# Second product of the experts in three fp16 parts: hidden values and weights split into high and low halves in a two-layer decoder kernel

## The chip, the cores and the metric

One Trainium2 chip, one of its cores. The metric is the device time of one execution in microseconds. The engines are TensorE (PE; its weight loads are listed apart as PEld), VectorE (DVE), ScalarE (ACT), GpSimd (POOL) and SyncE (SP), which here only issues DMAs.

## What is computed

Two decoder layers on 2048 tokens (32 sequences of 64) of 128 features, each part followed by a layer norm: causal attention, cross attention and a ternary convolution FFN in layer 0; rotary attention, cross attention and a mixture of experts in layer 1. The change is in the last part. All eight experts are computed for every token and mixed by the gates:

```python
gates = jax.nn.softmax(x @ Wg + bg, axis=-1)
hmid = jax.nn.relu(jnp.einsum('bsh,ehd->bsed', x, W1) + b1)      # 8 experts, 128 -> 512
eout = jnp.einsum('bsed,edh->bseh', hmid, W2) + b2               # 512 -> 128
y = jnp.einsum('bse,bseh->bsh', gates, eout)
return x + y
```

## The kernel before

The tokens are cut into eight jobs of 256. A job first runs its fronts (`job_tensor`, `job_scalar`, `job_vector`, `job_gpsimd`, `job_sync`: everything up to the input x6 of the experts) and then its experts (`experts_tensor` and its four companions). Jobs of even and odd number form two streams with their own buffers and PSUM banks, so at any time two jobs are in their fronts and a third is in its experts.

Each of these is a generator that yields a planned time ahead of each piece of work. `in_time` merges the generators of an engine by these times, so the tables `START`, `STRETCH`, `EXPERTS_AFTER`, `UNIT`, `SETUP` and `WHEN` set the order of instructions on every engine and nothing else; when something runs is settled by semaphores. All engines run in order. `START` places the jobs, `WHEN` times `STRETCH` the steps of a front, `UNIT` the units of the experts, and `prepare(t)` with `SETUP` the preparation of the weights in the fronts of the first two jobs.

The experts of a job are 40 units: for each expert four blocks of 128 hidden features and one unit that spreads the expert's gate over the partitions (L1567). In a block, `up` makes three fp16 products of 128x256 (x and w1 are held as high and low halves, L1553 to L1555) in the bank pZ; ScalarE reads them with bias and relu into `hh` (`hidden`, L1641), which frees the bank for the next `up`; and `LAG` = 3 units later `down` multiplies w2 by `hh` in fp32 into pY (L1583). Where all four blocks of an expert are in, VectorE multiplies by the gate (ym, L1699) and GpSimd adds to acc (L1736). The last job has three banks for `up` and two for `down`, as the streams' banks are then free.

GpSimd otherwise computes rstd for the layer norms of the fronts (L1484), which VectorE's normalisation (L1296) waits for, and adds biases (L1490). The weights w1 come in eight pieces of 128x512 through four staging slots (`stage`): SP loads, ScalarE casts the high half (L576), GpSimd subtracts for the low half (L611). w2 is loaded straight to its fp32 place. A piece's load waits for the subtraction four pieces earlier. In a front, a step of the attention goes scores (TensorE), maximum and difference (L1213, L1221, VectorE), exp (L1048, ScalarE), transposition (L804, TensorE), high half (L1041, ScalarE), low half (L1228, VectorE), product with the values (L819, TensorE).

## Times and profile before

| | us |
|---|---|
| median of 3 runs | 744.08 |
| lowest and highest run | 737.91 and 745.43 |
| the profiled execution | 745.1 |
| its span | 743.3 |
| mean granted clock of TensorE | 0.902 |

The span is the time from the first to the last instruction in the profile. Busy times of an engine are unions: an instruction's duration covers its latency too, and independent instructions of one engine overlap at their edges. An fp32 product of 128x256 shows as two records.

### The profile page before, as it was taken

To read this page: it belongs to the slowest core of one execution; us is meant where nothing else is said; L and a number is where in the kernel's file an instruction comes from. 1 tells how busy PE (TensorE), PEld (TensorE's weight loads), DVE (VectorE), ACT (ScalarE), POOL (GpSimd) and SP (SyncE) were. 2 spreads that over 40 slices of the span, in tenths; PEclk is the share of its full clock that TensorE was granted. 3 is DMA by queue.
4 is the path that set the end of the run, shared out by engine and by line. 5 is a ranking of instruction groups with operands and counts; after the bars stand their busy time and mean duration, and the time that the engine had idled before them with its cause. 6 is when DMAs were issued, how large, how long until landed. Compare 5 with 4: busy or idle time off the path is not lost.

```text
span 743.3 us, 14436 instructions
## 1 busy us (share of the span) xinstructions
PE 618.1 (83%) x5234; PEld 410.1 (55%) x5234; DVE 527.1 (71%) x1429; ACT 397.6 (53%) x906; POOL 141.2 (19%) x193
## 2 busy tenths in 40 slices
PE   4445576869999899989999899989998999788696
PEld 2223243545666566655666566656665757465464
DVE  5465577856788778887888779788877887645411
ACT  3123333535666556655674567466756666446353
POOL 6022012030112102120203020302021111111212
PEclk9555687558999999999999999999999999999989
DMA  9200232111000301020001100120012000000000
GB/s 266 62 29 16 63 107 89 54 37 58 1 30 3 100 1 30 2 82 19 29 3 45 56 30 2 37 65 19 13 37 65 1 30 2 8 1 2 7 1 8
DMA packets 35945, 28.01 MB, mean 38 GB/s; under 512 B 3801, under 2 KB 32481, under 8 KB 35874
## 3 DMA queue, kind: packets, MB, share of 16 engines
q1 hardware_dynamic: 35154, 25.65, 11.5%
q10 hardware_dynamic: 720, 1.44, 0.8%
q8 instruction: 42, 0.69, 0.4%
q14 instruction: 29, 0.24, 0.1%
HBM read 19.73 MB, written 7.34 MB: 36 GB/s over the span
## 4 chain that ended last, share of the span: by engine, by line
PE 55%; DVE 17%; issue 13%; ACT 8%; POOL 4%; DMA 1%; SPq 0%; POOLq 0%; ACTq 0%; DVEq 0%
PE pY L1583 12%; PE pS L729 8%; PE pT L804 6%; PE pG L819 4%; PE pT L729 4%; PE pS L793 4%; PE pZ L1553 3%; DVE pt L1228 3%; PE pG L729 2%; PE pG L767 2%; PE pZ L1555 2%; PE pZ L1554 2%; DVE sx L1221 2%; ACT hh L1641 1%; POOL acc L1736 1%
## 5 line engine op out<-in xcount | busy, mean ns | idle before, releaser
L1583 PE MATMUL pY<-hh,w2e 128*128 128x256 f32 x480 | 151.8, 398 | 0.0
L1641 ACT ACTIVATE hh<-pZ,cols 128x256 f32<-128x256 f32 x235 | 111.3, 474 | 71.3 <-PE pZ L1555 70.9
L1736 POOL TENSOR_TENSOR acc<-acc,ym 128x256 f32<-128x256 f32 x64 | 47.0, 734 | 288.4 <-DVE ym L1699 288.4
L1213 DVE TENSOR_REDUCE mx<-pS 128x8 f32<-128x512 f32 x96 | 66.1, 688 | 38.8 <-PE pS L793 37.3
L1041 ACT CAST pt<-pT 128x512 f16<-128x512 f32 x96 | 56.1, 584 | 56.4 <-PE pT L804 55.7
L1228 DVE TENSOR_TENSOR pt<-pT,pt 128x512 f16<-128x512 f32 x96 | 65.8, 686 | 20.0 <-ACT pt L1041 19.2
L1583 PEld LDWEIGHTS pY<-hh,w2e 128*128 128x128 f32 x480 | 73.8, 192 | 9.7 <-issue 2.0
L1553 PE MATMUL pZ<-x6h,w1e 128*128 128x256 f16 x235 | 66.2, 282 | 10.6 <-ACT hh L1641 10.0
L1048 ACT ACTIVATE pr<-sx 128x512 f32<-128x512 f32 x96 | 60.3, 630 | 20.8 <-DVE sx L1221 20.1
L804 PE MATMUL pT<-consts,pr 128*128 128x128 f32 x384 | 69.0, 308 | 2.9 <-ACT pr L1048 2.8
L1484 POOL TENSOR_TENSOR rstd<-ve,half 128x2 f32<-128x2 f32 x40 | 28.1, 704 | 211.3 <-DVE ve L1289 211.3
L1221 DVE TENSOR_TENSOR sx<-pS,mx 128x512 f32<-128x512 f32 x96 | 66.1, 689 | 2.3
L1555 PE MATMUL pZ<-x6h,w1e 128*128 128x256 f16 x235 | 65.7, 280 | 0.0
L1554 PE MATMUL pZ<-x6h,w1e 128*128 128x256 f16 x235 | 65.5, 279 | 0.0
L819 PEld LDWEIGHTS pG<-vb,pt 128*64 128x64 f16 x1536 | 35.3, 118 | 45.7 <-DVE pt L1228 34.2
L819 PE MATMUL pG<-vb,pt 128*64 128x36 f16 (+1 forms) x1536 | 43.4, 188 | 19.7 <-DVE pt L1228 10.9
L804 PEld LDWEIGHTS pT<-consts,pr 128*128 128x128 f32 x384 | 47.4, 154 | 18.6 <-ACT pr L1048 9.3
L793 PE MATMUL pS<-ks,qs 128*64 128x256 f16 x384 | 42.7, 306 | 7.2 <-DVE qs L1200 5.3
L1699 DVE TENSOR_TENSOR ym<-pY,gB 128x256 f32<-128x256 f32 x60 | 25.3, 422 | 24.9 <-PE pY L1583 23.8
L729 PE MATMUL pS<-xT,wp 128*128 128x256 f32 x96 | 32.7, 439 | 10.9 <-DMA cT<-in_cT 6.3
L1296 DVE TENSOR_SCALAR x<-z,mv,rstd 128x128 f32<-128x128 f32 x80 | 28.5, 398 | 18.0 <-POOL rstd L1484 16.9
L1553 PEld LDWEIGHTS pZ<-x6h,w1e 128*128 128x128 f16 x235 | 23.1, 98 | 30.7 <-ACT hh L1641 18.2
(225 smaller groups left out, 1161.6 us busy)
## 6 DMA issues: line engine op xcount, KB each, us to landing
...
```

The costliest lines, as they stand in the source:

```text
L729: return nc.tensor.matmul(o, a, b, start=start, stop=stop)
L793: last = nc.tensor.matmul(S_[S * b:S * b + S, 256 * g:256 * g + 256], k.qs[:, 2 * half + g, lo:lo + S], k.ks[m][:, 2 * half + g, :, lo:lo ...
L804: last = nc.tensor.transpose(T_[:, p * P:(p + 1) * P], k.pr[:, s, n % 2, p * P:(p + 1) * P], ident)
L819: last = nc.tensor.matmul(G_[S * b:S * b + S, c:c + (2 - part) * VW], k.pt[:, s, n % 2, part, p * P + S * b:p * P + S * b + S], v, start=( ...
L1213: V.tensor_reduce(k.mx[:, s, n % 2, :], S_.rearrange("p (h s) -> p h s", s=S), AX_X, ALU.max).then_inc(k.shifted[s], 1)
L1221: V.tensor_tensor(k.sx[:, s, n % 2, :].rearrange("p (h s) -> p h s", s=S), S_.rearrange("p (h s) -> p h s", s=S), k.mx[:, s, n % 2, :, Non ...
L1228: V.tensor_tensor(k.pt[:, s, n % 2, 1, :], T_, k.pt[:, s, n % 2, 0, :], ALU.subtract).then_inc(k.probs_lo[s], 1)
L1553: nc.tensor.matmul(o, a[0], b[0], start=start, stop=False)
L1554: nc.tensor.matmul(o, a[0], b[1], start=False, stop=False)
L1555: return nc.tensor.matmul(o, a[1], b[0], start=False, stop=stop)
L1583: nc.tensor.matmul(down_bank(k, J, e), k.w2e[:, cols], k.hh[:, e % 2, j, :], start=(j == 0), stop=(j == EB - 1)).then_inc(k.down_b, 1)
L1641: nc.scalar.activation(k.hh[:, e % 2, j, :], up_bank(k, J, n), ACT.Relu, bias=k.cols[:, B1COL + b:B1COL + b + 1]).then_inc(k.up_read, 1)
```

## The change

Hidden values: `hidden` writes the relu in fp32 to a staging slot (`relu_out`, a slot of `stage`, four of them by block number); a new `hidden_hi` on ScalarE copies it to fp16 in `hh`; GpSimd subtracts the two for the low half. The slot is free again with that subtraction, so the relu of four blocks later waits for it. `down` makes three fp16 products and waits for the subtraction. Weights: w2 is kept in two fp16 halves and goes through the staging slots like w1, in turn with it, so there are sixteen pieces. All tables have new numbers.

```diff
-PIECES = EXPERTS * ED // 512
+PIECES = 2 * EXPERTS * ED // 512
...
-START = [21.2, 95.25, 169.3, 243.35, 317.4, 391.45, 465.5, 539.55]
-STRETCH = [1.35] * JOBS
+START = [30.8, 104.85, 178.8, 252.75, 326.7, 400.5, 474.35, 547.8]
+STRETCH = [1.35, 1.3481, 1.3481, 1.3481, 1.3472, 1.3472, 1.3423, 1.3463]
...
-SETUP = 1.473
+SETUP = 0.7962
...
-    k.w2e = sb("w2e", [P, EXPERTS * EB * P])
+    k.w2e = sb("w2e", [P, 2, EXPERTS * EB * P], F16)
...
-    k.hh = sb("hh", [P, 2, EB, ST])
+    k.hh = sb("hh", [P, 2, EB, 2, ST], F16)
...
+def relu_out(k, b):
+
+    return k.stage[:, b % SLOTS, 0:ST]
+
+
 def piece_views(k, piece):
 
-    cols = slice(piece * 512, (piece + 1) * 512)
-    return k.stage[:, piece % SLOTS], k.w1e[:, 0, cols], k.w1e[:, 1, cols]
+    cols = slice(piece // 2 * 512, (piece // 2 + 1) * 512)
+    w = (k.w1e, k.w2e)[piece % 2]
+    return k.stage[:, piece % SLOTS], w[:, 0, cols], w[:, 1, cols]
...
-        yield prepare(70.0 + 6.0 * piece)
+        yield prepare(70.0 + 4.0 * piece)
...
-        sp.dma_start(k.stage[:, piece % SLOTS], ins["w1e"][:, cols]).then_inc(k.expert_w_in[piece % SLOTS], 16)
-        sp.dma_start(k.w2e[:, cols], ins["w2e"][:, cols]).then_inc(k.w2_in, 16)
+        cols = slice(piece // 2 * 512, (piece // 2 + 1) * 512)
+        src = (ins["w1e"], ins["w2e"])[piece % 2]
+        sp.dma_start(k.stage[:, piece % SLOTS], src[:, cols]).then_inc(k.expert_w_in[piece % SLOTS], 16)
...
-        pe.wait_ge(k.up_read, UNITS * J.n + n + 1)
+        pe.wait_ge(k.hid_lo, BLOCKS * J.n + b + 1)
...
-        nc.tensor.matmul(down_bank(k, J, e), k.w2e[:, cols], k.hh[:, e % 2, j, :], start=(j == 0), stop=(j == EB - 1)
-                         ).then_inc(k.down_b, 1)
+        mm3(down_bank(k, J, e), (k.w2e[:, 0, cols], k.w2e[:, 1, cols]), (k.hh[:, e % 2, j, 0, :], k.hh[:, e % 2, j, 1, :]),
+            j == 0, j == EB - 1).then_inc(k.down_b, 1)
...
         act.wait_ge(k.up_done, UNITS * J.n + n + 1)
+        if BLOCKS * J.n + b >= SLOTS:
+            act.wait_ge(k.hid_lo, BLOCKS * J.n + b - SLOTS + 1)
+        nc.scalar.activation(relu_out(k, b), up_bank(k, J, n), ACT.Relu, bias=k.cols[:, B1COL + b:B1COL + b + 1]
+                             ).then_inc(k.up_read, 1)
+
+    def hidden_hi(n):
+
+        e, j = unit(n)
+        b = EB * e + j
+        act.wait_ge(k.up_read, UNITS * J.n + n + 1)
         if BLOCKS * J.n + b >= 2 * EB:
             act.wait_ge(k.down_b, BLOCKS * J.n + b - 2 * EB + 1)
-        nc.scalar.activation(k.hh[:, e % 2, j, :], up_bank(k, J, n), ACT.Relu, bias=k.cols[:, B1COL + b:B1COL + b + 1]
-                             ).then_inc(k.up_read, 1)
+        nc.scalar.copy(k.hh[:, e % 2, j, 0, :], relu_out(k, b)).then_inc(k.hid_hi, 1)
...
             hidden(n)
+            yield up_at(J, n, 1.1)
+            hidden_hi(n)
...
+    for n in range(UNITS + LAG + 1):
+        if is_block(n):
+            e, j = unit(n)
+            b = EB * e + j
+            yield up_at(J, n, 1.6)
+            pool.wait_ge(k.hid_hi, BLOCKS * J.n + b + 1)
+            Q.tensor_tensor(k.hh[:, e % 2, j, 1, :], relu_out(k, b), k.hh[:, e % 2, j, 0, :], ALU.subtract
+                            ).then_inc(k.hid_lo, 1)
```

Lines of the changed kernel stand 13 to 32 higher than those of the kernel before. Three places show what stands where.

ScalarE, in the experts of the fourth job, beside two attentions of the fronts. Before (L1641 is the relu, L1048 an exp, L1041 the high half of transposed probabilities, L1056 a copy of attention output):

```order
L1641 ACTIVATE hh<-pZ,cols 128x256
L1048 ACTIVATE pr<-sx 128x512
L1041 CAST pt<-pT 128x512
L1641 ACTIVATE hh<-pZ,cols 128x256
L1056 COPY olo<-pG 128x128
L1041 CAST pt<-pT 128x512
L1048 ACTIVATE pr<-sx 128x512
L1641 ACTIVATE hh<-pZ,cols 128x256
L1048 ACTIVATE pr<-sx 128x512
```

The same place in the change (L1653 is the relu, L1663 the new copy, L1061 the exp, L1054 the high half):

```order
L1653 ACTIVATE stage<-pZ,cols 128x256
L1061 ACTIVATE pr<-sx 128x512
L1663 CAST hh<-stage 128x256
L1054 CAST pt<-pT 128x512
L1069 COPY olo<-pG 128x128
L1653 ACTIVATE stage<-pZ,cols 128x256
L1663 CAST hh<-stage 128x256
L1054 CAST pt<-pT 128x512
L1061 ACTIVATE pr<-sx 128x512
L1653 ACTIVATE stage<-pZ,cols 128x256
L1663 CAST hh<-stage 128x256
L1061 ACTIVATE pr<-sx 128x512
```

The copy stands behind the exp in the first block, and right behind its relu, ahead of a high half and of an exp, in the other two.

GpSimd, near the end of an experts' phase. Before (L1484 is rstd of a layer norm of the fronts, L1736 the addition to acc, L1739 the first step of the last layer norm):

```order
L1484 TENSOR_TENSOR rstd<-ve,half 128x2
L1490 TENSOR_TENSOR xb<-x,rows 128x256
L1736 TENSOR_TENSOR acc<-acc,ym 128x256
L1484 TENSOR_TENSOR rstd<-ve,half 128x2
L1736 TENSOR_TENSOR acc<-acc,ym 128x256
L1739 TENSOR_SCALAR m_ve<-m_mv 128x2
```

In the change (L1759 is the new subtraction, L1497 rstd, L1768 the addition):

```order
L1759 TENSOR_TENSOR hh<-stage,hh 128x256
L1497 TENSOR_TENSOR rstd<-ve,half 128x2
L1759 TENSOR_TENSOR hh<-stage,hh 128x256
L1503 TENSOR_TENSOR xb<-x,rows 128x256
L1759 TENSOR_TENSOR hh<-stage,hh 128x256 x2
L1768 TENSOR_TENSOR acc<-acc,ym 128x256
L1497 TENSOR_TENSOR rstd<-ve,half 128x2
L1759 TENSOR_TENSOR hh<-stage,hh 128x256
L1768 TENSOR_TENSOR acc<-acc,ym 128x256
L1771 TENSOR_SCALAR m_ve<-m_mv 128x2
```

Each rstd now has subtractions ahead of it and behind it.

TensorE, in the tail (the experts of the last job). Before:

```order
L1553 MATMUL pZ<-x6h,w1e 128x256
L1554 MATMUL pZ<-x6h,w1e 128x256
L1555 MATMUL pZ<-x6h,w1e 128x256
L1553 MATMUL pS<-x6h,w1e 128x256
L1554 MATMUL pS<-x6h,w1e 128x256
L1555 MATMUL pS<-x6h,w1e 128x256
L1583 MATMUL pG<-hh,w2e 128x256
L1567 MATMUL pT<-gTh,sel 128x256
```

In the change (L1566 to L1568 are the three products of either layer, L1580 the gate):

```order
L1567 MATMUL pS<-x6h,w1e 128x256
L1568 MATMUL pS<-x6h,w1e 128x256
L1566 MATMUL pG<-hh,w2e 128x256
L1567 MATMUL pG<-hh,w2e 128x256
L1568 MATMUL pG<-hh,w2e 128x256
L1580 MATMUL pT<-gTh,sel 128x256
```

The order of `up` and `down` is the same; one fp32 product has become three fp16 ones.

## Rows read from the trace of the kernel before

**Rows 1.** Page, part 1: engine, busy us (share of the span), instructions.
```profile
PE 618.1 (83%) x5234; PEld 410.1 (55%) x5234; DVE 527.1 (71%) x1429; ACT 397.6 (53%) x906; POOL 141.2 (19%) x193
```

**Rows 2.** Page, part 2: TensorE's granted clock in tenths, 40 slices of 18.6 us.
```profile
PEclk9555687558999999999999999999999999999989
```

**Rows 3.** Page, part 4: the chain that ended last, by engine and by line.
```profile
PE 55%; DVE 17%; issue 13%; ACT 8%; POOL 4%; DMA 1%; SPq 0%; POOLq 0%; ACTq 0%; DVEq 0%
...
PE pY L1583 12%; PE pS L729 8%; PE pT L804 6%; PE pG L819 4%; PE pT L729 4%; PE pS L793 4%; PE pZ L1553 3%; DVE pt L1228 3%; PE pG L729 2%; PE pG L767 2%; PE pZ L1555 2%; PE pZ L1554 2%; DVE sx L1221 2%; ACT hh L1641 1%; POOL acc L1736 1%
```

**Rows 4.** Stretches: us, busy us of each engine (instructions), clock, DMA share, GB/s.
```profile
core 0: us, PE busy (x) PEld busy (x) DVE busy (x) ACT busy (x) POOL busy (x), PEclk, DMA share, GB/s
93.00:167.00 74.00, 52.18 (x408) 34.37 (x408) 53.91 (x140) 29.60 (x62) 15.44 (x17) 0.66 0.23 72
...
422.00:467.00 45.00, 42.47 (x438) 29.85 (x436) 37.67 (x90) 29.48 (x69) 7.22 (x10) 1.00 0.04 13
```

**Rows 5.** Pieces of the chain in order of time: start us, us, what.
```profile
427.94 0.43 PE pY L1583 x2
...
429.14 0.63 PE pY L1583 x2
...
430.34 0.11 PE pZ L1554
```

**Rows 6.** Groups by form: count, busy us, mean ns, idle before, releaser.
```profile
L611 POOL TENSOR_TENSOR w1e<-stage,w1e 128x512 f16<-128x512 f32 x8 | 9.2, 1154 | 55.6 <-ACT w1e L576 55.6
...
L576 ACT CAST w1e<-stage 128x512 f16<-128x512 f32 x8 | 5.0, 619 | 0.0
...
L1000 ACT CAST x6h<-pG 128x256 f16<-128x256 f32 x8 | 3.0, 372 | 16.8 <-PE pG L767 16.8
```

**Rows 7.** Timeline of ScalarE in the tail: start us, us, instruction.
```profile
720.07 0.47 ACT L1641 ACTIVATE hh<-pT,cols 128x256 f32<-128x256 f32 x1 [0.29 <-PE pT L1555]
720.45 0.47 ACT L1641 ACTIVATE hh<-pZ,cols 128x256 f32<-128x256 f32 x1
721.05 0.37 ACT L1632 COPY gB<-pS 128x256 f32<-128x256 f32 x1
...
724.50 0.37 ACT L1632 COPY gB<-pZ 128x256 f32<-128x256 f32 x1
```

**Rows 8.** Chain, 422 to 478 us: first and last of six ScalarE pieces.
```profile
422.87 0.38 ACT xT L1010
...
475.20 0.43 ACT pr L1073
```

**Rows 9.** Page, part 5: groups of instructions with the idle time before them.
```profile
L1641 ACT ACTIVATE hh<-pZ,cols 128x256 f32<-128x256 f32 x235 | 111.3, 474 | 71.3 <-PE pZ L1555 70.9
L1736 POOL TENSOR_TENSOR acc<-acc,ym 128x256 f32<-128x256 f32 x64 | 47.0, 734 | 288.4 <-DVE ym L1699 288.4
...
L1041 ACT CAST pt<-pT 128x512 f16<-128x512 f32 x96 | 56.1, 584 | 56.4 <-PE pT L804 55.7
```

**Rows 10.** Chain: the last addition of two jobs' experts, one after the other.
```profile
400.67 0.73 POOL acc L1736
...
478.26 0.73 POOL acc L1736
```

**Rows 11.** Timeline: a pair of L1296 beside a GpSimd instruction, and one alone.
```profile
76.34 0.93 POOL L1499 TENSOR_SCALAR xb<-x,scal 128x256 f32<-128x256 f32 x1
76.39 0.97 DVE L1296 TENSOR_SCALAR x<-z,mv,rstd 128x128 f32<-128x128 f32 x2 [0.82 <-POOL rstd L1484]
...
690.53 0.60 DVE L1296 TENSOR_SCALAR x<-z,mv,rstd 128x128 f32<-128x128 f32 x2 [0.81 <-POOL rstd L1484]
```

**Rows 12.** A stretch of the tail, columns as in rows 4.
```profile
732.00:736.00 4.00, 4.00 (x25) 2.98 (x23) 0.42 (x1) 2.16 (x5) 0.72 (x1) 1.00 0.02 4
```

More of the change, by code:

```diff
@@ L65 @@
 COPIES = ["x1", "o1", "x3", "sv0", "sp0", "so0", "x4", "o2", "x5", "sq1", "sk1", "sp1", "so1"]
-START = [21.2, 95.25, 169.3, 243.35, 317.4, 391.45, 465.5, 539.55]
-STRETCH = [1.35] * JOBS
-EXPERTS_AFTER = [1.5, 1.3, -1.0, 1.1, 1.5, 1.4, 1.2, 12.9]
-UNIT = [1.43, 1.44, 1.44, 1.44, 1.43, 1.43, 1.44, 0.41]
-SETUP = 1.473
+START = [30.8, 104.85, 178.8, 252.75, 326.7, 400.5, 474.35, 547.8]
+STRETCH = [1.35, 1.3481, 1.3481, 1.3481, 1.3472, 1.3472, 1.3423, 1.3463]
+EXPERTS_AFTER = [1.3, 1.3, -0.7, -1.2, -4.0, -4.0, -4.0, -3.4]
+UNIT = [1.436, 1.44, 1.44, 1.44, 1.433, 1.43, 1.44, 0.571]
+SETUP = 0.7962
 STEP = 2.4
 GATES = 5.0
-WHEN = {"keys": 0.0, "values": -4.1, "spread0": 4.9, "mha0": 6.5, "k2": 19.1, "ln0": 20.1, "x1": 23.3,
[3 rows of a table removed]
+WHEN = {"keys": 0.0, "values": -2.85, "spread0": 4.55, "mha0": 6.5, "k2": 19.8, "ln0": 21.22, "x1": 23.51,
[4 rows of a table added]
 class Job:
@@ L297, in allocate @@
     k.up_read = sem("up_read")
+    k.hid_hi = sem("hid_hi")
+    k.hid_lo = sem("hid_lo")
     k.down_b = sem("down_b")
@@ L486, in copy_of, with hidden_f32 @@
     return bank, dst, bias
+def hidden_f32(k, i):
+    return k.hh[:, i].rearrange("p b l t -> p (b l t)").bitcast(F32)
+def relu_out(k, b):
+    return k.stage[:, b % SLOTS, 0:ST]
 def piece_views(k, piece):
-    cols = slice(piece * 512, (piece + 1) * 512)
-    return k.stage[:, piece % SLOTS], k.w1e[:, 0, cols], k.w1e[:, 1, cols]
+    cols = slice(piece // 2 * 512, (piece // 2 + 1) * 512)
+    w = (k.w1e, k.w2e)[piece % 2]
+    return k.stage[:, piece % SLOTS], w[:, 0, cols], w[:, 1, cols]
 def prepare(t):
@@ L501, in setup_sync @@
 def setup_sync(nc, sp, k, ins):
-    w1, w2, conv = k.stage[:, 0], k.hh[:, 0, 0:2].rearrange("p b t -> p (b t)"), k.hh[:, 1].rearrange("p b t -> p (b t)")
+    w1, w2, conv = k.stage[:, 0], hidden_f32(k, 0)[:, 0:HIDDEN], hidden_f32(k, 1)
     yield 2.0
@@ L529, in setup_sync @@
             sp.wait_ge(k.expert_w_lo, piece - SLOTS + 1)
-        cols = slice(piece * 512, (piece + 1) * 512)
-        sp.dma_start(k.stage[:, piece % SLOTS], ins["w1e"][:, cols]).then_inc(k.expert_w_in[piece % SLOTS], 16)
-        sp.dma_start(k.w2e[:, cols], ins["w2e"][:, cols]).then_inc(k.w2_in, 16)
+        cols = slice(piece // 2 * 512, (piece // 2 + 1) * 512)
+        src = (ins["w1e"], ins["w2e"])[piece % 2]
+        sp.dma_start(k.stage[:, piece % SLOTS], src[:, cols]).then_inc(k.expert_w_in[piece % SLOTS], 16)
 def setup_tensor(nc, pe, k):
@@ L572, in setup_scalar @@
     for piece in range(PIECES):
-        yield prepare(76.0 + 6.0 * piece)
+        yield prepare(76.0 + 4.0 * piece)
         src, hi, _ = piece_views(k, piece)
@@ L594, in setup_gpsimd @@
     pool.memset(k.xqh[:], 0.0).then_inc(k.set_pool, 1)
-    conv = k.hh[:, 1].rearrange("p b t -> p (b t)")
+    conv = hidden_f32(k, 1)
     taps = [conv[:, 0:HIDDEN], conv[:, HIDDEN:2 * HIDDEN], k.stage[:, 1]]
@@ L607, in setup_gpsimd @@
     for piece in range(PIECES):
-        yield prepare(77.0 + 6.0 * piece)
+        yield prepare(77.0 + 4.0 * piece)
         src, hi, lo = piece_views(k, piece)
@@ L616, in setup_vector @@
     V = nc.vector
-    w1, w2 = k.stage[:, 0], k.hh[:, 0, 0:2].rearrange("p b t -> p (b t)")
+    w1, w2 = k.stage[:, 0], hidden_f32(k, 0)[:, 0:HIDDEN]
     yield 0.0
@@ L1593, in experts_tensor @@
         pe.wait_ge(k.expert_w_lo, PIECES)
-        pe.wait_ge(k.w2_in, 16 * PIECES)
     else:
@@ L1729, in experts_gpsimd @@
     Q.tensor_tensor(k.xr[:, own(s)], k.x5[:, own(s)], k.x6[:, own(s)], ALU.add).then_inc(k.xr_done, 1)
-    for e in range(EXPERTS):
-        yield up_at(J, (EB + 1) * e + EB - 1 + LAG, 1.6)
-        ge = EXPERTS * J.n + e
-        pool.wait_ge(k.y_scaled, ge + 1)
-        if ge:
-            pool.wait_ge(k.acc_done, ge)
-        Q.tensor_tensor(k.acc[:], k.acc[:], k.ym[:, e % 2, :], ALU.add).then_inc(k.acc_done, 1)
+    for n in range(UNITS + LAG + 1):
[6 more added lines that the diff above has]
+                            ).then_inc(k.hid_lo, 1)
+        e, j = unit(n - LAG - 1)
+        if n > LAG and j == EB - 1:
+            yield up_at(J, n, 1.7)
+            ge = EXPERTS * J.n + e
+            pool.wait_ge(k.y_scaled, ge + 1)
+            if ge:
+                pool.wait_ge(k.acc_done, ge)
+            Q.tensor_tensor(k.acc[:], k.acc[:], k.ym[:, e % 2, :], ALU.add).then_inc(k.acc_done, 1)
     yield up_at(J, UNITS + LAG, 4.5)
```

1 line of the change is left out of this document (removed), and 7 rows, old and new, of the table WHEN.

## The prediction

> **What bounds the kernel now.** I read the page from the top, then the chain, then the stretches. The engines' busy shares come first: TensorE is busy in 83% of the span, VectorE in 71%, ScalarE in 53%, GpSimd in 19% [rows 1]. The slices of the granted clock then show the stages: in the first nine or ten of 40 (to about 180 us) it is mostly between 5 and 9 tenths, after that it is full, and the last two or three slices are a tail in which only the experts of the last job are left [rows 2]. The chain that ended last names TensorE for 55%, VectorE for 17%, issue for 13%, ScalarE for 8%, GpSimd for 4%; its largest line is the second product of the experts, L1583, with 12% [rows 3]. In the middle, from 422 to 467 us, TensorE is busy 42.47 of 45 us and VectorE 37.67 [rows 4]. The pieces of the chain there are TensorE instructions one behind the other: one fp32 product of the experts (two records) takes 0.43 us, or 0.63 us where its weight load is not covered; each of the three fp16 products of the first layer takes 0.11 us [rows 5]. So the middle is TensorE's, with VectorE close behind.
>
> **TensorE: 256 fp32 products become 768 fp16 ones.** Each goes from 0.43 to 3 x 0.11 = 0.33 us, since the new products have the form of L1553 to L1555 (128 weights columns, 256 columns, fp16) [rows 5]. What counts is what lies on the chain. L1583 into pY has 12.0% of 743.3, which is 89.2 us [rows 3]. In the tail half of the experts use pY: 4 x 4 x 0.43 = 6.9 us; I cost the tail apart. The middle keeps 82.3 us, and 0.10 of each 0.43 goes: **-19.1 us**. Bounds: nothing, if TensorE waits instead; -24 us, if the 0.2 us that a load costs where it is not covered also halves, in some six places of each of the seven periods of 78 us [rows 5, 10].
>
> **ScalarE: 256 more copies.** The relu stays and now writes fp32 to a staging slot; behind it stands a copy of 128x256 to fp16. No row has this copy from SBUF at this width. Below it stands half of the 128x512 cast of the staging pieces, 0.31 us of 0.619; above, the cast of 128x256 out of PSUM, 0.372 us [rows 6]. I take the upper one, as a fixed part does not halve. The copy waits for the relu in front of it (0.47 us), where an independent instruction starts after 0.38 us [rows 7]; with an allowance of 0.04 us for the semaphore one block adds about 0.4 us, 224 blocks outside the tail 90 us. What of this is on the chain? ScalarE has 53% of the span as busy time and 8% as chain, so by this share 15% of 90 us would be added, 14 us. The places themselves say less: between 422 and 478 us the chain passes six times through ScalarE [rows 8]. The order shows that the change puts the copy behind the urgent cast or exp at several tight places, and at others ScalarE idled before: 71.3 us ahead of relus and 56.4 us ahead of the casts of transposed probabilities, both for TensorE [rows 9]. I count one or two copies of 0.42 us per period ahead of a chain piece, 1.5 x 0.42 x 7 = 4.4 us. I take **+5 us**, bounds 0 and +14.
>
> **GpSimd: 256 subtractions, and what they do to VectorE.** The nearest rows are the fp16 subtraction at 128x512, 1.154 us, whose half is 0.58, and the fp32 addition at 128x256, 0.734 us [rows 6, 9]; I take 0.67 us. That is 172 us of work, GpSimd goes from 19% to 42%. It hides behind LAG = 3 units of about 1.9 us each (a period of 77.6 us, from one last addition to the next, over 40 units) [rows 10], since relu, copy and subtraction with hand-overs (my allowance: 0.04 and 0.08 us) take 0.47 + 0.04 + 0.37 + 0.08 + 0.67 = 1.6 us. Not hidden: the five rstd of a layer norm per job now stand in GpSimd's queue between subtractions, and the normalisation x (L1296) follows each. A pair of L1296 takes 0.60 us when GpSimd is quiet, and 0.97 us beside GpSimd's L1499 [rows 11]. There are 40 such pairs. If half of them meet a subtraction, that is 20 x 0.4 = 8 us, and half of this on the chain gives **+4 us**; bounds 0 and +16 (all of them, all on the chain). The Trainium skill, SBUF — State Buffer, section "SBUF: two separate sides", says that a VectorE instruction in a two-port mode and a GpSimd instruction lock each other out of a shared port pair, each for its whole length, whoever starts first. The trace agrees in direction; by the rule a pair that comes just after a subtraction has begun waits nearly all of it, and an estimate from the 0.67 us would make the term 20 x 0.67 / 2 = 6.7 us and the sum 2.7 us worse.
>
> **The tail.** Before, one expert of the last job takes 3.45 us, the distance of two gate copies [rows 7], and is TensorE's: 4.00 of 4 us busy [rows 12]. Now TensorE needs 4 x (0.32 + 0.33) + 0.11 = 2.7 us, GpSimd 4 x 0.67 + 0.73 = 3.4 us, ScalarE 4 x (0.51 + 0.28 to 0.37) + 0.3 = 3.4 to 3.8 us. So the tail changes hands: 3.6 us an expert, 8 x 0.15 = 1.2 us more, and once at the end a copy and a subtraction with their hand-overs (0.41 + 0.75 = 1.2 us) that the last product waits for. **+2.4 us**, bounds -1 and +6. Job by job the same latency at the end of an experts' phase is covered by the next fronts.
>
> **The setup.** The w2 pieces pass through staging too: eight more casts (0.62 us) and eight more subtractions (1.15 us) [rows 6]. By the new SETUP they stand earlier: the tap products, which stood on GpSimd behind the first rstd of job 0, now stand ahead of it, where GpSimd has nothing else. SP's queue has fifteen pieces ahead of the key scratch of job 1, where it had one; each waits for the subtraction four pieces back. Those stand early enough on GpSimd in the new order. I take **0**, bounds -3 and +4; the cover is ScalarE's and GpSimd's idle time of the first 80 us, and if a piece comes late, the keys of job 1 are late next.
>
> **The sum.** -19.1 + 5 + 4 + 2.4 + 0 = -7.7 us. The profiled execution took 745.1 us (span 743.3 and 1.8 around it), 1.0 above the median of 744.1. The forecast on the median is 736.4 us.
>
> **Rivals.**
> *No change, the TensorE gain goes to waits.* For it: VectorE is busy 84% of 422 to 467 us [rows 4], and the order of all engines is fixed by hand, so a shorter product only makes the next TensorE instruction wait where its input comes from VectorE. Against it: in this stretch the chain hardly leaves TensorE. With a third of the gain kept (-6) and the costs of 11 us unchanged it is 744 + 5 = 749 us; with two thirds kept (-13) and the costs the same, 742; likeliest about 744. Chance 0.28.
> *Slower: ScalarE takes over the path.* In the middle it is busy 29.48 of 45 us [rows 4]; with some 26 copies of 0.42 us it would be 40 of 45, 90%. From the point where more than a quarter of the 90 us of copies lands ahead of exps and casts that TensorE waits for, it eats the gain. At 35%: -19 + 32 + 4 + 2 = +19, 763 us; with less, from 750. Against it: the copies stand next to relus, ahead of which ScalarE idled most [rows 9]. Chance 0.20.
> *The clock in the tail.* TensorE would be busy 75% there instead of without a gap. From 93 to 167 us it is busy 52.18 of 74 us, 70%, and was granted 0.66 of its clock [rows 4]; at half clock an expert costs 5.4 us, 8 x 1.8 = 14 us more, and 736 becomes 750. Against it: in those 74 us much of the busy time was itself at half clock, so the work was thinner than the tail's will be. The rule of the Trainium skill, TensorE: Matmul & The Clock Gate, section "What's actually happening", that the gate follows how busy TensorE has been, stands behind this rival. Chance 0.05.
> *As forecast:* chance 0.47, 719 to 742.
>
> **How the numbers follow.** About 1% (7.4 us) is what a measurement of this kernel tells from no change. The forecast case lies mostly beyond it: 0.38 of its 0.47 faster, 0.09 within; of the no-change case 0.04 faster (more of the gain kept), 0.20 within, 0.04 slower; the other two slower with 0.21, within 0.04. That is faster 0.42, within 1% 0.33, slower 0.25. The range: low end 719 = 745 - 24 with the costs near their low bounds and 3 from the setup, less the 1.0 between profile and median; high end 757, into the ScalarE case, so that about 1 in 10 lies above. The likeliest case's own range is 719 to 742.
>
> **What would show it.** Right: the product into pY takes 0.33 us per block on the chain and its three lines together about 9% of it; the period of a job (distance of the last acc additions, 77.6 us now) falls to 76 to 77; about half of the pairs of L1296 take 1.0 us and more instead of 0.60; gate copies of the tail 3.5 to 3.8 us apart. Wrong: TensorE's new waits on ScalarE's copy of probabilities or on exps of several us per period (ScalarE case), on the subtraction in the middle (LAG too short), half clock after 705 us, or experts of job 0 that begin several us later than now (setup).

## The result and the profile after

The changed kernel takes **755.19 us** (median of 4 runs, 754.27 to 755.31), the kernel before on the same chip 742.05 us (4 runs, 737.91 to 745.43). The ratio is 1.0177, with a 95% interval of 1.0118 to 1.0236. It is slower, by some 13 us over this median; the later comparisons, on other chips, put the kernel before at 743.8 to 745.6 us, which leaves 10 to 11. The forecast was 736.4 us. The profiled execution took 755.13 us, with a span of 753.2 us.

Page of the changed kernel, parts 1 and 2 (busy us and share of each engine; TensorE's granted clock in tenths of 40 slices), which answer to [rows 1, 2]:

```profile
PE 597.1 (79%) x5490; PEld 393.1 (52%) x5490; DVE 540.5 (72%) x1429; ACT 485.6 (64%) x1170; POOL 318.0 (42%) x457
...
PEclk9555686669999999999999999999999999899798
```

TensorE works 21 us less than before, as it should, and the span is still 10 us longer: there are 31 us more in which it has nothing. Its granted clock is full in the middle as before; of the last seven slices three are lower (9, 8, 9, 9, 7, 9, 8), where one was.

Stretches of the changed kernel, the columns of [rows 4] (behind the busy times stand the granted clock, the DMA share and GB/s); the last one answers to [rows 12]:

```profile
422.00:467.00 45.00, 40.14 (x458) 28.32 (x455) 38.88 (x91) 35.82 (x90) 21.42 (x32) 1.00 0.04 13
708.00:716.00 8.00, 4.91 (x19) 2.51 (x19) 2.77 (x10) 3.06 (x9) 2.07 (x4) 0.50 0.06 16
718.00:744.00 26.00, 22.27 (x170) 14.63 (x167) 2.97 (x7) 23.50 (x61) 21.29 (x33) 1.00 0.01 2
732.00:736.00 4.00, 3.40 (x28) 2.29 (x27) 0.42 (x1) 3.60 (x10) 3.35 (x6) 1.00 0.00 2
```

In the middle TensorE fell from 42.47 to 40.14 of 45 us, while VectorE rose, with no instruction more in the program, and GpSimd tripled. In the tail ScalarE (3.60 of 4 us) and GpSimd (3.35) are now the busy ones. The granted clock is at its lower level (0.50) at the start of the tail, behind a gap in TensorE's work, and full from 718 us on, where the experts run. The kernel before has such a stretch too:

```profile
705.00:709.00 4.00, 3.55 (x14) 2.14 (x14) 0.84 (x2) 1.70 (x5) 0.00 (x0) 0.50 0.00 0
```

Groups of the changed kernel (count, busy us, mean ns, idle before), to be held against [rows 6, 9]:

```profile
L1759 POOL TENSOR_TENSOR hh<-stage,hh 128x256 f16<-128x256 f32 x256 | 172.4, 674 | 257.8 <-ACT hh L1663 256.3
L1653 ACT ACTIVATE stage<-pZ,cols 128x256 f32<-128x256 f32 x235 | 111.7, 475 | 33.5 <-PE pZ L1568 32.1
L1663 ACT CAST hh<-stage 128x256 f16<-128x256 f32 x256 | 103.8, 405 | 5.7
...
L1566 PE MATMUL pY<-hh,w2e 128*128 128x256 f16 x240 | 66.9, 279 | 1.8 <-POOL hh L1759 1.4
...
L1309 DVE TENSOR_SCALAR x<-z,mv,rstd 128x128 f32<-128x128 f32 x80 | 37.8, 512 | 13.2 <-POOL rstd L1497 12.4
```

The subtraction takes 674 ns (0.67 forecast) and the copy 405 ns (0.37). TensorE's products into pY wait 1.4 us for the subtraction in the whole span, those into pG, which only the tail has, another 2.7 us; all of it lies in the tail, none in the middle. But the normalisation of x, which the change doesn't touch, is busy for 37.8 us, where the same 80 instructions (L1296) took 28.5 us before:

```profile
L1296 DVE TENSOR_SCALAR x<-z,mv,rstd 128x128 f32<-128x128 f32 x80 | 28.5, 398 | 18.0 <-POOL rstd L1484 16.9
```

The chain that ended last reaches back over only a fifth of the span in this profile (9% TensorE, 4% VectorE), so it isn't used; I cut the span by two instructions instead, which every version has. Timeline of VectorE of the changed kernel, first logits of job 0, of job 7, and the last normalisation:

```profile
171.30 0.17 DVE L1689 TENSOR_TENSOR gl<-pZ,rows 128x16 f32<-128x16 f32 x1
...
709.15 0.16 DVE L1689 TENSOR_TENSOR gl<-pZ,rows 128x16 f32<-128x16 f32 x1
...
750.34 0.60 DVE L1740 TENSOR_SCALAR xr<-xr,m_mv,m_rstd 128x128 f32<-128x128 f32 x2 [1.13 <-POOL m_rstd L1773]
```

The *middle* is the distance of the first two (537.9 us), the *tail* that of the last two (41.2 us). The same rows of the kernel before give a middle of 530.3 and a tail of 37.4:

```profile
172.74 0.17 DVE L1666 TENSOR_TENSOR gl<-pZ,rows 128x16 f32<-128x16 f32 x1
...
703.05 0.16 DVE L1666 TENSOR_TENSOR gl<-pZ,rows 128x16 f32<-128x16 f32 x1
...
740.40 0.60 DVE L1717 TENSOR_SCALAR xr<-xr,m_mv,m_rstd 128x128 f32<-128x128 f32 x2 [1.13 <-POOL m_rstd L1741]
```

So the loss is 7.6 us in the middle and 3.8 in the tail.

### The profile page after: what moved, and what is told of

Its sections match the earlier page's. It is cut to its first block and busy times, and to the rows that moved or that the text cites. A ratio compares the mean times of both kernels' runs of the same rounds, so it can differ in the third digit from the quotient of the medians.

```text
span 753.2 us, 15728 instructions
## 1 busy us (share of the span) xinstructions
PE 597.1 (79%) x5490; PEld 393.1 (52%) x5490; DVE 540.5 (72%) x1429; ACT 485.6 (64%) x1170; POOL 318.0 (42%) x457
## 5 line engine op out<-in xcount | busy, mean ns | idle before, releaser
L1759 POOL TENSOR_TENSOR hh<-stage,hh 128x256 f16<-128x256 f32 x256 | 172.4, 674 | 257.8 <-ACT hh L1663 256.3
L1653 ACT ACTIVATE stage<-pZ,cols 128x256 f32<-128x256 f32 x235 | 111.7, 475 | 33.5 <-PE pZ L1568 32.1
L1663 ACT CAST hh<-stage 128x256 f16<-128x256 f32 x256 | 103.8, 405 | 5.7
L1054 ACT CAST pt<-pT 128x512 f16<-128x512 f32 x96 | 56.1, 584 | 32.5 <-PE pT L817 32.1
L1061 ACT ACTIVATE pr<-sx 128x512 f32<-128x512 f32 x96 | 60.6, 631 | 19.7 <-DVE sx L1234 19.6
L1566 PE MATMUL pZ<-x6h,w1e 128*128 128x256 f16 x235 | 65.9, 281 | 7.9 <-ACT stage L1653 6.5
L1566 PE MATMUL pY<-hh,w2e 128*128 128x256 f16 x240 | 66.9, 279 | 1.8 <-POOL hh L1759 1.4
L1567 PE MATMUL pY<-hh,w2e 128*128 128x256 f16 x240 | 66.2, 276 | 0.0
L1568 PE MATMUL pY<-hh,w2e 128*128 128x256 f16 x240 | 66.2, 276 | 0.0
L1568 PE MATMUL pZ<-x6h,w1e 128*128 128x256 f16 x235 | 64.9, 276 | 0.0
L1497 POOL TENSOR_TENSOR rstd<-ve,half 128x2 f32<-128x2 f32 x40 | 28.2, 704 | 79.4 <-DVE ve L1302 77.8
L832 PEld LDWEIGHTS pG<-vb,pt 128*64 128x64 f16 x1536 | 35.0, 118 | 48.5 <-DVE pt L1241 39.2
L1768 POOL TENSOR_TENSOR acc<-acc,ym 128x256 f32<-128x256 f32 x64 | 46.7, 730 | 20.2 <-DVE ym L1722 20.2
L1309 DVE TENSOR_SCALAR x<-z,mv,rstd 128x128 f32<-128x128 f32 x80 | 37.8, 512 | 13.2 <-POOL rstd L1497 12.4
```

Source lines behind the costliest of these rows:

```text
L832: last = nc.tensor.matmul(G_[S * b:S * b + S, c:c + (2 - part) * VW], k.pt[:, s, n % 2, part, p * P + S * b:p * P + S * b + S], v, start=( ...
L1061: nc.scalar.activation(k.pr[:, s, n % 2, :], k.sx[:, s, n % 2, :], ACT.Exp, scale=scale_mha).then_inc(k.exps[s], 1)
L1566: nc.tensor.matmul(o, a[0], b[0], start=start, stop=False)
L1567: nc.tensor.matmul(o, a[0], b[1], start=False, stop=False)
L1568: return nc.tensor.matmul(o, a[1], b[0], start=False, stop=stop)
L1653: nc.scalar.activation(relu_out(k, b), up_bank(k, J, n), ACT.Relu, bias=k.cols[:, B1COL + b:B1COL + b + 1]).then_inc(k.up_read, 1)
```

## The experiments

All times are medians of the kernel; "x" is the busy time of the 80 normalisations (L1296 before, L1309 or a line near it in the others). Middle, tail and x are from the one profiled execution, which can lie up to 2 us from the median (*tail_vector*: 4.8), so a difference of a microsecond between two middles says little. *Before* is about 744 in all comparisons.

| version | time us | middle | tail | x |
|---|---|---|---|---|
| before | 744 | 530.3 | 37.4 | 28.5 |
| after | 755.19 | 537.9 | 41.2 | 37.8 |
| neither | 725.85 | 517.2 | 33.0 | 28.1 |
| scalar_only | 732.90 | 520.1 | 37.5 | 28.1 |
| gpsimd_only | 744.32 | 528.5 | 38.1 | 39.2 |
| low_unused | 740.56 | 528.1 | 35.1 | 39.2 |
| fill_only | 732.07 | 521.5 | 34.3 | 30.0 |
| long_fill | 739.01 | 523.4 | 38.7 | 32.1 |
| long_fill4 | 735.18 | 523.7 | 34.4 | 32.1 |
| half_sub | 732.27 | 521.7 | 33.9 | 31.6 |
| quiet_unused | 729.66 | 518.5 | 35.5 | 24.1 |
| quiet | 745.36 | 527.3 | 41.3 | 24.1 |
| quiet_tail | 741.15 | 526.8 | 37.9 | 24.1 |
| two_products | 720.84 | 512.4 | 29.9 | 28.1 |

### The parts one by one

**neither**: the new product and tables without either half's cost. The low half of the hidden values is left out and the high half is used twice.

```
-        nc.scalar.activation(relu_out(k, b), up_bank(k, J, n), ACT.Relu, ...)
+        nc.scalar.activation(k.hh[:, e % 2, j, 0, :], up_bank(k, J, n), ACT.Relu, ...)
-            hidden_hi(n)
-            Q.tensor_tensor(k.hh[:, e % 2, j, 1, :], relu_out(k, b), k.hh[:, e % 2, j, 0, :], ALU.subtract)
```

> The changed kernel without its two new steps: the relu writes fp16 straight into the high half as one ScalarE instruction, and the second product uses the high half in the place of both (the low half of the hidden values is left out). TensorE's three fp16 products, the sixteen pieces and the new times stay. Theory A (the TensorE gain of 0.10 us a block is real and the copies and subtractions eat it): 742 - 19 = 723 us, at most 730. Theory B (the gain was never to be had, since VectorE and the fixed order bound the middle): 738 to 745 us. Theory C (the new times themselves cost): 745 or more.

Measured 725.85 us (725.16 to 727.04), ratio 0.9766 (0.9704 to 0.9829) to 743.8: 18.0 us faster. But only 13.1 of them lie in the middle (530.3 to 517.2); 4.3 are the tail's.

**gpsimd_only**: *neither* with the 256 subtractions, from a staging slot with old weights, and the product waits for them. The three products are the changed kernel's; what the subtraction leaves is not the low half of the hidden values.

> As neither, and GpSimd's 256 subtractions are back (their first operand is a staging slot with old weights, so the low half is no part of the hidden values); the product waits for them. ScalarE has no copy. If GpSimd's queue and its port shared with VectorE are what costs (normalisation pairs at 1.0 us instead of 0.6): 8 to 15 us above neither. If ScalarE's copies are what costs: within 4 us of neither.

744.32 us (741.41 to 745.64, 10 runs), ratio 1.0014 (0.9982 to 1.0046): the subtractions alone eat the whole gain, 18.5 us, of which 11.3 in the middle and 5.1 in the tail.

**scalar_only**: *neither* with relu to fp32 and the copies, which the product waits for, and no subtraction; the low half is left out, the high half used twice.

> As the changed kernel with relu in fp32 and the copy on ScalarE, but without GpSimd's subtractions; the product uses the high half twice. If ScalarE's 104 us of copies are what costs: 10 us or more above neither, and TensorE's waits on ScalarE grow. If GpSimd is what costs: within 4 us of neither; the tail should then already be at 3.8 us an expert, as it is ScalarE's.

732.90 us (731.65 to 734.25), ratio 0.9858 (0.9781 to 0.9934): +7.0 us, 2.9 in the middle and 4.5 in the tail. 18.5 and 7.0 make 25.5 of the 29.3 us between *neither* and the changed kernel; 4 us come only with both.

**old_times** (the changed kernel with the tables of before, the starts moved by 9.6 us and the new SETUP) and **new_times_alone** (the kernel before with the new tables):

> The changed kernel whole, with the times of the kernel before (START moved by 9.6 so that the preparation of the weights stays where the change has it). If the new times are good: some us above 755. If they are what costs: 745 or below. Theory A says that they matter little: 750 to 760 us.

> The kernel before with only the new tables of times; product, hidden values and weight pieces as before. By the forecast, and by old_times (752.65 with the old tables in the changed kernel), the tables are worth nothing: 741 to 747. If they were made for the shorter product and hurt the longer one, 748 to 755; if they carry a gain of their own, 735 to 740.

752.65 us (750.7 to 757.23), ratio 1.0134 (1.0061 to 1.0206), and 742.34 us (740.83 to 743.63, 10 runs), ratio 0.9992 (0.9965 to 1.0019). The tables are worth nothing that can be measured, with either product. *new_times_alone* shows one thing more: only 1 of its 40 pairs of x is stretched, where 9 were before, and its middle is only 0.9 us shorter. So a stretched pair need not cost its whole length (the tables differ too, so this is no clean test).

### GpSimd: wait, queue, or VectorE held up

**low_unused**: *gpsimd_only*, but nobody uses what is subtracted (the high half is used twice); only the relu of eight blocks later waits for the subtraction.

```
-        pe.wait_ge(k.hid_lo, BLOCKS * J.n + b + 1)
+        pe.wait_ge(k.up_read, UNITS * J.n + n + 1)
```

> As gpsimd_only (ScalarE writes the high half straight from the bank, GpSimd does 256 subtractions from a staging slot), but the product no longer waits for the subtraction: it uses the high half twice, and what GpSimd writes is read by nobody (the low half of the hidden values is left out of the result). Only the next writing of the same high half, eight blocks later, waits for it. GpSimd's load and its reads of SBUF stay, the wait of TensorE on it goes. If what GpSimd cost (725.85 to 744.32 us) is its load on VectorE (locked while GpSimd reads) and on its own queue (rstd behind subtractions), the time stays at 739 to 744. If it is TensorE that waits for low halves, the time falls to 726 to 731. Both share it: 731 to 739; the tail (last logits to last sum 38.1 us with the wait, 33.0 without a subtraction) should then fall to 33 to 34 and the periods stay at 77.

740.56 us (737.91 to 743.99, 10 runs), ratio 0.9944 (0.9921 to 0.9968). TensorE's wait was worth 3.8 us, nearly all in the tail (38.1 to 35.1). 14.7 us over *neither* stay, with a middle of 528.1: they come from GpSimd's load, not from TensorE's wait for it.

**fill_only**: *gpsimd_only* with `Q.memset(k.hh[:, e % 2, j, 1, :], 0.0)` in place of the subtraction.

> As gpsimd_only, with each subtraction replaced by a fill of the low half with zeros on GpSimd (256 fills of 256 columns, fp16; low half of the hidden values left out): GpSimd reads nothing from SBUF, the product still waits for it, and it still stands in GpSimd's queue at the same places. If the cost is the lock between VectorE and a GpSimd operation that reads SBUF, the time falls to 727 to 732 and the x normalisation (L1309) goes back from 530 to under 420 ns. If it is the wait and the queue and the fill is as long as the subtraction (674 ns), 740 to 744. If the fill is only half as long, the queue and wait theory gives about 733 to 737, and the duration of L1309 tells which of the two it is.

732.07 us (730.1 to 733.34), ratio 0.9834 (0.9797 to 0.9871). A fill takes 318 ns, so this alone couldn't part load from reads. **long_fill**: *low_unused* with a fill of 688 columns, each behind the one before. **long_fill4**: the same on four tiles in turn, without that wait.

```
+            if BLOCKS * J.n + b >= 4:
+                pool.wait_ge(k.hid_lo, BLOCKS * J.n + b - 3)
-            Q.tensor_tensor(k.hh[:, e % 2, j, 1, :], relu_out(k, b), k.hh[:, e % 2, j, 0, :], ALU.subtract)
+            Q.memset(k.fill[b % 4][:], 0.0)
```

> As low_unused (740.56 us; the product uses the high half twice, the low half is left out), with each of GpSimd's 256 subtractions replaced by a fill of a tile of its own, 688 columns wide so that it should take about as long as the subtraction (an estimate from the 256 columns in 318 ns and 2304 in 2018 ns: 0.68 us). Nobody waits for it, it stands in GpSimd's queue at the same places, and it reads nothing from SBUF. Queue theory (rstd and additions stand behind 0.68 us operations): 738 to 741, as low_unused. Lock theory (VectorE held up while GpSimd reads SBUF): 726 to 730 with L1309 at 393 ns instead of 530. Half each: 732 to 735.

> As long_fill, with four tiles of 688 columns in turn, so that no fill has to wait for the one before (the low half is left out again, the high half used twice). Queue theory (what costs is that GpSimd's rstd, sums and additions stand behind 0.68 us operations): 737 to 741, as low_unused (740.6) and long_fill (739.0). Lock theory: 727 to 731. Mixed, with the busy time of L1309 (28.1 us for 80 without GpSimd's work, 39.2 with the subtraction) as the lock's own measure: 732 to 736.

*long_fill*: 739.01 us (738.37 to 740.71, 10 runs), ratio 0.994 (0.9917 to 0.9962). By the time alone this looks like the queue theory. The stretches say otherwise: its middle fell to 523.4, its tail rose to 38.7, since four fills in a row took 3.04 us there where *low_unused* had 2.56 us for four subtractions. *long_fill4* without that wait: 735.18 us (733.93 to 737.53), ratio 0.9877 (0.9841 to 0.9914), a fill 677 ns. A GpSimd instruction of the same length costs 5.4 us less when it reads nothing, and still 9.3 us over *neither*.

**half_sub**: *low_unused* with subtractions over 128 of the 256 columns (432 ns).

> As low_unused, with each subtraction over 128 of the 256 columns (the low half, unused, is left out; the high half used twice): an estimated 0.35 to 0.4 us for each of 256 instead of 0.68, reads halved too. If the cost goes with GpSimd's busy time, about half of low_unused's 14.7 us over neither: 732 to 735. If a fixed part per operation counts (a place in the queue, a semaphore), 737 to 740. If only the tail's throughput and long operations ahead of rstd count, 728 to 731.

732.27 us (732.01 to 734.19), ratio 0.9834 (0.9797 to 0.987): +6.4 us instead of +14.7.

What goes along with the middle in most of these is x. *gpsimd_only* and *low_unused* add 11.1 us of it, and 11.3 and 10.9 us of middle. With *long_fill4* and *fill_only* some 2.5 us of middle come that x doesn't account for. Timelines of GpSimd and VectorE around one and the same layer norm; first *neither*, with TensorE's transposes of x behind it:

```profile
411.64 0.72 POOL L1497 TENSOR_TENSOR rstd<-ve,half 128x2 f32<-128x2 f32 x1 [13.99 <-DVE ve L1302]
...
412.40 0.60 DVE L1309 TENSOR_SCALAR x<-z,mv,rstd 128x128 f32<-128x128 f32 x2
...
413.06 0.44 PE L780 MATMUL pG<-consts,x 128*128 128x128 f32 x2 [0.28 <-DVE x L1309]
```

*gpsimd_only*:

```profile
417.70 0.72 POOL L1497 TENSOR_TENSOR rstd<-ve,half 128x2 f32<-128x2 f32 x1 [2.03 <-DVE ve L1302]
...
418.39 0.67 POOL L1757 TENSOR_TENSOR hh<-stage,hh 128x256 f16<-128x256 f32 x1
...
418.46 0.94 DVE L1309 TENSOR_SCALAR x<-z,mv,rstd 128x128 f32<-128x128 f32 x2
...
419.46 0.44 PE L780 MATMUL pG<-consts,x 128*128 128x128 f32 x2 [0.62 <-DVE x L1309]
```

*long_fill4* (its lines stand two further down):

```profile
415.78 0.72 POOL L1499 TENSOR_TENSOR rstd<-ve,half 128x2 f32<-128x2 f32 x1 [1.89 <-DVE ve L1304]
...
416.44 0.67 POOL L1762 MEMSET fill<- 128x688 f16 x1
...
416.53 0.73 DVE L1311 TENSOR_SCALAR x<-z,mv,rstd 128x128 f32<-128x128 f32 x2
```

*half_sub*:

```profile
416.79 0.72 POOL L1497 TENSOR_TENSOR rstd<-ve,half 128x2 f32<-128x2 f32 x1 [2.27 <-DVE ve L1302]
...
417.47 0.42 POOL L1758 TENSOR_TENSOR hh<-stage,hh 128x128 f16<-128x128 f32 x1
...
417.55 0.69 DVE L1309 TENSOR_SCALAR x<-z,mv,rstd 128x128 f32<-128x128 f32 x2
```

Rstd waits at the head of GpSimd's queue for VectorE; meanwhile a subtraction gets ready behind it. When rstd ends, both that subtraction and the pair of x instructions are released, 0.07 to 0.09 us apart in these rows. The pair takes 0.94 us instead of 0.60 beside a subtraction, 0.73 beside a fill, 0.69 beside a half one, and TensorE waits 0.34 us longer (0.62 instead of 0.28). Of 40 pairs 33 take 0.85 us or more in *gpsimd_only* and in *low_unused*, 28 in the changed kernel, 7 in *neither*, 9 in the kernel before; the latter meet other instructions of GpSimd, mostly its additions to acc.

The first instruction of each pair, taken alone, shows how the time is lost (*neither*, *gpsimd_only*, *long_fill4*):

```profile
412.40 0.35 DVE L1309 TENSOR_SCALAR x<-z,mv,rstd 128x128 f32<-128x128 f32 x1
...
418.46 0.68 DVE L1309 TENSOR_SCALAR x<-z,mv,rstd 128x128 f32<-128x128 f32 x1
...
416.53 0.66 DVE L1311 TENSOR_SCALAR x<-z,mv,rstd 128x128 f32<-128x128 f32 x1
```

In the second and third it ends at 419.14 and 417.19 us, in each case 0.08 us behind the end of GpSimd's instruction. That distance is 0.08 us wherever a pair begins just behind one GpSimd instruction and outlasts it, be it a subtraction of 0.67 or 0.42 us, a long fill or an addition of 0.73 us. Beside a subtraction the second instruction starts only at its end, too; beside a fill it starts at its usual 0.26 us, and so loses less. A short fill of 0.32 us that began 0.09 us ahead of the pair leaves it at 0.60: the fill is over before the first instruction would end anyway. The Trainium skill, SBUF — State Buffer, section "SBUF: two separate sides", says that a VectorE instruction in a two-port mode and a GpSimd instruction lock each other out of a shared pair of ports for a whole instruction. The trace agrees: the first instruction is held to the end of GpSimd's. The pair loses 0.34 us and not the 0.60 that were left of the subtraction, since a part of the first instruction's own 0.35 us passes inside the wait.

### The collision taken away

**quiet_unused** is *low_unused*, **quiet** the changed kernel, with one wait more, behind each rstd:

```
         Q.tensor_tensor(k.rstd[:, own(s)], k.ve[:, own(s)], k.half[:, own(s)], ALU.pow).then_inc(k.ln_rstd[s], 1)
+        pool.wait_ge(k.ln_done[s], J.times(5 * TS, TS * (n + 1)))
```

> As low_unused (740.56 us; low half left out, high half used twice), with one wait more: behind each of the 40 rstd GpSimd waits until VectorE's pair that uses it is done, so no subtraction runs beside that pair. The subtractions stay, 256 of 0.68 us, and come about 0.9 us later there. If the collision is the middle's cost: pairs back to 0.60 us, middle (first to last logits) 528 to 518 or 520 us, time 728 to 733. If GpSimd's load or its queue costs as such: no gain or a loss from the wait, 739 to 745.

> The changed kernel with that wait behind the 40 rstd. Collision theory: the stretched pairs (28 of 40) go, 8 to 10 us less, less what the later subtractions cost TensorE, whose product waits for them here: 745 to 750. Rival, that the subtractions' lateness decides: 755 to 762.

*quiet_unused*: 729.66 us (729.19 to 730.89), ratio 0.9809 (0.9768 to 0.9849), which is 10.9 us less than *low_unused* with the same 256 subtractions. *quiet*: 745.36 us (742.3 to 746.43, 10 runs), ratio 1.0005 (0.9984 to 1.0026), 9.8 us less than the changed kernel. All 40 pairs are at 0.60 us in both. Timeline of *quiet*:

```profile
416.31 0.72 POOL L1497 TENSOR_TENSOR rstd<-ve,half 128x2 f32<-128x2 f32 x1 [1.29 <-DVE ve L1302]
...
417.07 0.60 DVE L1309 TENSOR_SCALAR x<-z,mv,rstd 128x128 f32<-128x128 f32 x2
...
417.75 1.30 POOL L1760 TENSOR_TENSOR hh<-stage,hh 128x256 f16<-128x256 f32 x2 [0.72 <-DVE x L1309]
```

A wait that holds GpSimd up for 0.72 us makes the kernel faster, and gives back 10.9 of the 14.7 us of load. On VectorE it changes x and hardly anything else: the durations of its instructions in the middle add up to 13.8 us less than in *low_unused*, 13.3 of them in x. Some 2 us of this are pairs that meet additions in *neither* as well, so a part of the 10.9 us may be theirs; *neither* with the wait was not run. Rstd itself starts 0.08 to 0.09 us after its input in the mean, in *neither*, *low_unused* and the changed kernel alike, so it wasn't rstd that stood behind subtractions.

### The tail, and the versions that take another way

**tail_vector** (the changed kernel, the last job's 32 subtractions on VectorE) and **quiet_tail** (with the wait of *quiet* as well):

> The changed kernel with the 32 subtractions of the last job alone moved to VectorE, which is nearly idle by then (438 ns each there in vector_sub against 674 on GpSimd). The time from the last job's logits to the last output was 41.2 us with both halves, 37.4 with ScalarE's copies alone. If GpSimd's subtraction and its additions in one queue set the tail, it falls to 37.5 to 39 and the time to 751 to 753. If ScalarE's copies and gates set it, it stays at 41 and the time at 755.

> As quiet, with the last job's subtractions on VectorE (tail_vector alone measured 751.17 against 755.19). If the two are independent their gains add: 740 to 746, no slower than the kernel before (744). If quiet gains nothing, 751 to 757.

751.17 us (749.58 to 755.96), ratio 1.0101 (1.0046 to 1.0157), and **741.15 us** (739.71 to 744.34, 10 runs), ratio 0.9972 (0.995 to 0.9994). The tail falls from 41.2 to 38.4 and 37.9, the gains add, and the change as a whole comes out 0.3% faster than the kernel before. In the tail of the changed kernel two gate copies are 3.89 us apart (3.45 before [rows 7]); ScalarE's timeline there:

```profile
721.00 0.37 ACT L1644 COPY gB<-pZ 128x256 f32<-128x256 f32 x1
...
723.26 0.47 ACT L1653 ACTIVATE stage<-pZ,cols 128x256 f32<-128x256 f32 x1 [0.27 <-PE pZ L1568]
...
724.89 0.37 ACT L1644 COPY gB<-pT 128x256 f32<-128x256 f32 x1
```

and TensorE's, which stands for the subtraction in between:

```profile
722.39 0.28 PE L1566 MATMUL pG<-hh,w2e 128*128 128x256 f16 x1 [0.48 <-POOL hh L1759]
```

**vector_sub**: all 256 subtractions on VectorE.

> As the changed kernel, with the 256 subtractions moved from GpSimd to VectorE at the same places in the table. GpSimd's part falls to that of the kernel before, VectorE gains 256 operations of an estimated 0.3 to 0.4 us (77 to 102 us on top of 540, of which the lock gives some back). If GpSimd (its slow subtraction, its queue, the lock) is the cause, 736 to 745, with a tail of 36 to 38 us instead of 41.2. If VectorE is too near its bound (72% busy), its load takes over the path: 755 to 775.

788.92 us (788.53 to 792.01), ratio 1.0609 (1.0569 to 1.065). 438 ns each, 112 us; the distance of two jobs' first logits, in the mean of the first six, goes from 78.6 us in the changed kernel to 84.8 us. GpSimd is the better place for them outside the tail.

**two_products**: the hidden values rounded to fp16, their low half left out; weights high and low, two products.

```
-        mm3(down_bank(k, J, e), (w2e high, w2e low), (hh high, hh low), ...)
+        for i in (0, 1):
+            last = nc.tensor.matmul(down_bank(k, J, e), k.w2e[:, i, cols], k.hh[:, e % 2, j, 0, :], ...)
```

> The hidden values are rounded to fp16 by ScalarE straight from the bank and their low half is left out of the computation: the second product has two parts (weights high and low) instead of three; no copy, no subtraction. Against the version with neither split (725.85 us) 256 matmuls of 0.11 us go from TensorE, 28 us of work. If TensorE sets the period, as the 18 us for 25 us of work suggest, some 20 us go: 704 to 710. If VectorE and ScalarE now bound the period (62 and 54 us busy of 75 in the changed kernel), under half of it: 714 to 722.

**720.84 us** (720.11 to 721.32), ratio 0.9685 (0.9652 to 0.9717): the fastest of all. It pays with the precision of the hidden values. Against *neither* TensorE has 28 us less to do (256 products of 0.11), and the time falls by only 5.0, the middle by 4.8: from *neither* on, TensorE's work sets little of the middle.

**lag4** (LAG = 4) and **lag4_same** (LAG = 4 with the experts' starts as with 3):

> The changed kernel with the second product four units behind the first instead of three (LAG = 4). If part of the 29 us over the version with neither split is TensorE waiting for late low halves (3.8 us by gpsimd_only less low_unused, and some 4 us more that both halves cost together), 747 to 751. If the low halves come from engines that are behind in throughput, or only the load counts, a later product changes nothing in the middle and adds about one unit at the end: 754 to 757.

> The changed kernel with LAG = 4 and the experts of each job starting where they do with LAG = 3 (lag4 moved them by a unit per job). If the 4 us that both halves cost only together are TensorE's waits for late low halves, 749 to 753. If the lag is not what costs, 754 to 758, a unit longer at the end. If the moved products now collide with the chain of the next job, as in lag4, over 765.

806.93 us (805.69 to 811.45), ratio 1.0869 (1.081 to 1.0928), and 788.74 us (787.62 to 791.28), ratio 1.0598 (1.056 to 1.0636). Neither says whether late low halves cost something: moving the product by a unit moved it against everything else in the hand-made order, and TensorE's waits between 250 and 640 us rose at most places. Waits of TensorE there in *lag4_same* (us in total, times, longest), which are 4.2, 6.3 and 2.2 us in the changed kernel:

```profile
PE pY L1622 <- ACT gT L1671: 12.4, 5, 2.9
PE pG L780 <- DVE x L1309: 8.7, 14, 1.0
PE pS L806 <- DVE qs L1213: 7.0, 5, 2.0
```

## Why the prediction was wrong

The forecast was -7.7 us; between the two profiled executions it became +10.0 (745.1 to 755.13). Step by step:

- **TensorE, -19.1 us in the middle.** *neither* gives 13.1 there. The whole of *neither*, 18.0 us, looks like the forecast's number, but 4.3 of it are the tail's, which I had costed apart. So this term was 6 us too large. The price of a product was right (three records 0.11 us apart). That all of it on the chain would turn into time was not, and *two_products* shows how little more TensorE's work is worth from there. What takes over in *neither* no run shows.
- **GpSimd, +4 us.** This is the step that failed most: *gpsimd_only* has 11.3 us more in the middle. Duration (0.67) and price of a stretched pair (0.4; measured 0.34, or 0.43 in the mean with those that meet two instructions) were right. The count was somewhat low. I let 20 of 40 pairs meet a subtraction, and 33 are stretched in *gpsimd_only* and 28 in the changed kernel, because rstd holds back the very subtraction that then starts with the pair. But 7 and 9 are stretched without any subtraction, which the sum overlooked, so x grows by 11.1 us in *gpsimd_only* and 9.3 in the changed kernel, not far from the forecast's 8. What failed is the step behind it, "half of this on the chain". The middle rises by 11.3 us in *gpsimd_only* where x rises by 11.1. The added wait takes 13.4 us of x out of the middle of *low_unused* and the middle falls by 9.6; in the changed kernel it is 12.0 of x and 10.6. So 0.7 to 1 of it was on the path. Of the 7.3 us missing, 1.6 are the larger growth of x at the forecast's half, and 5.7 the half. The value lay well inside the bounds (0 to +16), but I had taken it from the lower part.
- **ScalarE, +5 us.** 2.9 us in the middle by *scalar_only*: the term was too large by 2. The rival in which ScalarE takes over the path didn't come.
- **Both halves together.** After less *neither*, the middle is 20.6 us longer; the subtractions alone give 11.3 and the copies 2.9. 6.4 us come only with both, and the sum had no term for that. (Of the kernel's whole time it is 4, as the tail's loss is 8.2 us with both and 5.1 and 4.5 with one.) It isn't the pairs of x: in *quiet*, which has none stretched, the middle is 10.1 us over *neither*, of which *scalar_only* and *quiet_unused* give 2.9 and 1.3, so 5.9 are left there too. The rows name a candidate, two more VectorE instructions that meet GpSimd's. In the changed kernel ve (L1302) takes 262 ns in the mean and kh (L1472) 772, where *gpsimd_only* has 170 and 495. Over 40 and 8 instructions that is 5.9 us, and *quiet* has 5.8 us of it over *quiet_unused*. One of each is stretched in nearly every period, and TensorE waits for kh:

```profile
429.37 0.72 POOL L1768 TENSOR_TENSOR acc<-acc,ym 128x256 f32<-128x256 f32 x1
429.49 0.89 DVE L1472 TENSOR_TENSOR kh<-pr 128x256 f32<-128x256 f32 x1
...
430.44 0.28 PE L742 MATMUL pS<-blockb,identb 128*128 128x256 bf16 x1 [0.47 <-DVE kh L1472]
...
469.91 0.67 POOL L1759 TENSOR_TENSOR hh<-stage,hh 128x256 f16<-128x256 f32 x1
470.04 0.56 DVE L1302 TENSOR_SCALAR ve<-mv 128x2 f32<-128x2 f32 x1
```

The sums agree, but no run isolates it, and the runs with LAG = 4 don't decide it, so the cause of this term stays open.
- **The tail, +2.4 us.** 3.8 measured. It changed hands as said; an expert takes 3.89 us, not 3.6, with ScalarE busy 3.60 of 4 us, GpSimd 3.35, and each waiting at times for the other two. The gate copies are 2.94 us apart in *neither*, 3.45 with the subtractions alone and 3.52 with the copies alone, so neither half by itself makes the 3.89.
- **Setup and tables, 0.** Right: the first logits are at 171.30 us, 172.74 before, and both table runs show nothing.

In the middle that is 6.0 (TensorE) + 7.3 (GpSimd) - 2.1 (copies) + 6.4 (both) = 17.6 us worse than forecast (-10.1 became +7.6), in the tail 1.4 more, at the start 1.4 less.

The change came out slower, which the forecast had given 0.25. Of the rivals, "no change, the TensorE gain goes to waits" came nearest in its mechanism, though its waits on VectorE were not the ones behind shorter products but VectorE's own instructions made longer. The clock rival didn't come: half clock stood at 708 to 716 us, ahead of most of the tail's experts, which ran at the full clock. That is after 705 us, as the sign of being wrong had it, but the kernel before shows it at that place too. The other signs: the pairs of x were the right row (28 of 40 stretched, where "about half" was said); the distance of the jobs' first logits rose from 77.5 to 78.6 us, where the period was to fall from 77.6 to 76 or 77; the gate copies at 3.89 us lay outside 3.5 to 3.8; TensorE's direct wait for the subtraction in the middle didn't show.
